# Writing out the steady-state loop of a software-pipelined two-layer graph network

### What is the reference?

```python
h = jnp.maximum(_layernorm(x), 0.0)
x = x + _L0_gnn_ref(h, adj, ...)
h = jnp.maximum(_layernorm(x), 0.0)
x = x + _L1_gnn_ref(h, nodemask, adj, ...)

# _L0_gnn_ref
Q, K, V = h @ Wq.T, h @ Wk.T, h @ Wv.T
alpha = softmax(Q @ K.T / sqrt(128) + (adj == 0) * -1e9)
H = alpha @ V
h = _layernorm(_swish(H), ln1_w, ln1_b) @ W1.T + b1
h = _layernorm(_swish(h), ln2_w, ln2_b) @ W2.T + b2
return _layernorm(h, lnf_w, lnf_b)

# _L1_gnn_ref, the direction that this input uses
h = node @ W_loop.T
g = h @ Wg_loop.T
vals = (h + b_loop) * sigmoid(g + bg_loop)
out = (adj == 1).T @ vals
return relu(out)
```

### Which lines change?

The loop is replaced by straight code for all steps: every address and every count is now a constant. The eleven semaphore increments per step are dropped, as they stood only beside waits on registers. The operations, their order on each engine and the semaphores between engines are the same. The calls below that are not shown whole differ only in the one line.

```diff
--- before.py
+++ after.py
@@ -254,31 +254,22 @@
 
         def run(engine, step, stages):
 
-
-            first_looped = -(-(max(stages.values()) + SLOTS) // SLOTS) * SLOTS
-            for i in range(first_looped):
+            for i in range(G + max(stages.values())):
                 step(i, i % SLOTS)
-            with engine.Fori(first_looped, G - SLOTS + 1, SLOTS) as i:
-                for u in range(SLOTS):
-                    step(i + u, u)
-            for i in range(G, G + max(stages.values())):
-                step(i, i % SLOTS)
 
         def stage(name, work, i, u):
 
             g = i - SKEW[name]
-            if not isinstance(i, int) or 0 <= g < G:
+            if 0 <= g < G:
                 work(g, (u - SKEW[name]) % SLOTS)
 
         def first(name, i):
 
-            return isinstance(i, int) and i == SKEW[name]
+            return i == SKEW[name]
 
         def wait(engine, semaphore, count):
 
-            if not isinstance(count, int):
-                engine.wait_ge(semaphore, count)
-            elif count > 0:
+            if count > 0:
                 engine.wait_ge(semaphore, min(count, G))
 
         def graph(tensor, g, width):
@@ -440,14 +431,12 @@
 
             def add_bias(g, s):
                 wait(pool, norm_done["0"], g + 1)
-                pool.sem_inc(waits_taken, 1)
                 nc.gpsimd.tensor_tensor(tiles(graph(x_all, g, W)), tiles(graph(x_all, g, W)),
                                         lnf_b.unsqueeze(1).to_broadcast([P, T, D]), ALU.add).then_inc(x_plus_b_ready, 1)
 
             def residual(g, s):
                 wait(pool, x_plus_b_ready, g + 1)
                 wait(pool, norm_done["f"], g + 1)
-                pool.sem_inc(waits_taken, 1)
                 nc.gpsimd.tensor_tensor(tiles(graph(x2_all, g, W)), lnf[s][:, :, :], tiles(graph(x_all, g, W)), ALU.add).then_inc(x2_ready, 1)
 
             def step(i, u):
@@ -510,7 +499,6 @@
             def norm0(g, s):
                 wait(act, transposed["0"], g - 1)
                 wait(act, shift_done, g + 1)
-                act.sem_inc(waits_taken, 1)
                 for t in range(T):
                     last = nc.scalar.activation(xn0[s][:, t, :], graph(x_all, g * T + t, D), ACT.Identity,
                                                 bias=shift[s][:, t:t + 1], scale=rstd["0"][s][:, t:t + 1])
@@ -680,7 +666,6 @@
             def mean_variance(n, g, s):
                 wait(dve, norm_done[n], g - 1)
                 wait(dve, stats_done[n], g + 1)
-                dve.sem_inc(waits_taken, 1)
                 for t in range(T):
                     last = v.bn_aggr(mean_var[n][s][:, t, :], stats[n][s][:, t, :])
                 last.then_inc(mean_var_done[n], 1)
@@ -783,7 +767,7 @@
                                        ALU.add, ALU.mult).then_inc(vals_ready, 1)
 
             def add_messages(g, s):
-                if not isinstance(g, int) or g >= SLOTS:
+                if g >= SLOTS:
                     dve.wait_ge(result_out[s], results_out(g, s))
                 wait(dve, aggregated, g + 1)
                 v.scalar_tensor_tensor(result[s][:, :, :], tiles(ps_t2out[:, 0:W]), 0.0, tiles(graph(x2_all, g, W)),
@@ -1089,12 +1073,12 @@
 
 def graphs_in(g, s):
 
-    return 16 * (g // SLOTS + 1) if isinstance(g, int) else (g - s) * (16 // SLOTS) + 16
+    return 16 * (g // SLOTS + 1)
 
 
 def results_out(g, s):
 
-    return 16 * (g // SLOTS) if isinstance(g, int) else (g - s) * (16 // SLOTS)
+    return 16 * (g // SLOTS)
 
 
 
```

### What did one profiled run look like?

One profiled execution on the slowest core, in us unless ns is written; L12 is line 12 of the kernel. 1 busy time (PEld: TensorE's weight loads), 2 busy tenths in 40 slices (PEclk: granted clock), 3 DMA queues, 4 the chain that ended last, 5 costly groups with the idle time before them and its releaser, 6 DMA issues. The chain is left out here.

```text
span 262.8 us, 8237 instructions
## 1 busy us (share of the span) xinstructions
PE 238.3 (91%) x1713; PEld 217.7 (83%) x1713; DVE 233.9 (89%) x1138; ACT 217.7 (83%) x648; POOL 225.1 (86%) x460
## 2 busy tenths in 40 slices
PE   1896799989999999999999999999999999978683
PEld 0685688889898999999999998999989999967562
DVE  2549788999999999999999999999999999999752
ACT  3478888889898899898989898999998998876561
POOL 4622799999999999999999999999999998898630
PEclk9999999999999999999999999999999999999998
DMA  5612232211123222222212122223211200000011
GB/s 188 172 60 61 64 86 89 64 46 55 58 73 85 80 80 80 64 76 79 79 43 80 58 80 80 80 80 80 79 41 60 60 21 20 22 31 33 22 58 46
DMA packets 14422, 17.81 MB, mean 68 GB/s; under 512 B 1728, under 2 KB 10048, under 8 KB 14400
## 3 DMA queue, kind: packets, MB, share of 16 engines
q1 hardware_dynamic: 13824, 16.78, 22.0%
q10 hardware_dynamic: 576, 0.79, 0.8%
HBM read 13.37 MB, written 4.19 MB: 67 GB/s over the span
## 5 line engine op out<-in xcount | busy, mean ns | idle before, releaser
L396 POOL TENSOR_TENSOR rstd<-var_eps,minus_half 128x2 f32<-128x2 f32 x128 | 92.2, 728 | 1.5
L596 ACT ACTIVATE prob<-mask,neg_max 128x256 f32<-128x256 f32 x64 | 32.0, 502 | 15.2 <-DVE neg_max L759 14.8
L390 POOL TENSOR_TENSOR var_eps<-mean_var,eps 128x2 f32<-128x2 f32 x128 | 27.3, 213 | 16.3 <-DVE mean_var L685 13.8
L402 POOL TENSOR_TENSOR xn<-s,rstd 128x256 f32<-128x256 f32 x64 | 39.2, 613 | 1.5
L972 PEld LDWEIGHTS ps_attn<-qkv,probT 128*128 128x128 f32 x256 | 33.5, 192 | 1.7 <-ACT probT L563 0.2
L1006 PE MATMUL ps_t2out<-vals,edges 128*128 128x128 f32 x256 | 33.9, 276 | 0.8 <-DVE result L789 0.8
L677 DVE BATCH_NORM_STATS2 stats<-x_all 128x6 f32 (+1 forms) x128 | 30.4, 278 | 4.3 <-DMA x_all<-in_x 4.3
L972 PE MATMUL ps_attn<-qkv,probT 128*128 128x128 f32 x256 | 33.8, 275 | 0.0
L945 PE MATMUL ps_scores<-hT,qkv 128*128 128x256 f32 x128 | 33.8, 388 | 0.0
L929 PE MATMUL ps_rel<-relW,h2T 128*128 128x256 f32 x128 | 32.9, 379 | 0.0
L685 DVE BATCH_NORM_AGGREGATE mean_var<-stats 128x2 f32<-128x6 f32 x256 | 31.1, 162 | 1.5 <-issue 0.2
(11 more groups left out here) (95 smaller groups left out, 650.9 us busy)
## 6 DMA issues: line engine op xcount, KB each, us to landing
adj_all<-in_adj SPq DMA_DIRECT2D x32, 256.0 KB, 2.7
x_all<-in_x SPq DMA_DIRECT2D x32, 128.0 KB, 2.1
out<-result SPq DMA_DIRECT2D x32, 128.0 KB, 1.7
square<-in_square ACTq DMA_DIRECT2D x1, 320.0 KB, 3.7
rows<-in_rows ACTq DMA_DIRECT2D x1, 256.0 KB, 3.8
square<-in_square ACTq DMA_DIRECT2D x1, 192.0 KB, 3.0
columns<-in_columns ACTq DMA_DIRECT2D x1, 3.0 KB, 3.5
```

What stands on the lines that cost most here:

```text
L390: nc.gpsimd.tensor_tensor(var_eps[n][s][:, :], mean_var[n][s][:, :, 1], eps[:, :], ALU.add).then_inc(eps_added[n], 1)
L396: nc.gpsimd.tensor_tensor(rstd[n][s][:, :], var_eps[n][s][:, :], minus_half[:, :], ALU.pow).then_inc(rstd_done[n], 1)
L402: nc.gpsimd.tensor_tensor(to[s][:, :, :], source[s][:, :, :], rstd[n][s][:, :].unsqueeze(2).to_broadcast([P, T, D]), ALU.mult).then_inc(no ...
L596: last = nc.scalar.activation(prob[s][:, t, :], mask[s][:, t, :], ACT.Exp, bias=neg_max[s][:, t:t + 1], scale=-1.0, accum_out=prob_sum[s][ ...
```

### How fast was the old version?

| | |
|---|---|
| median of 3 runs | 264.17 us (263.54 to 264.94) |
| span of the profiled execution | 262.8 us |
| busy PE / PE weight load | 238.3 / 217.7 us |
| busy DVE / POOL / ACT | 233.9 / 225.1 / 217.7 us |
| instructions | 8237 |
| mean granted TensorE clock | 0.996 |
| instruction-fetch DMA, two queues | 22 packets, 0.23 MB |

### What was predicted before the run?

The prediction took PE, DVE and POOL as nearly full in twenty looped iterations, so only gaps between operations could go: 264.17 us less 2.7 us at ten turn-arounds gives 261.5 us, range 258.6 to 264.2.

### What happened to the run time?

The edit saved 1.0% of the run time.

The changed kernel takes 260.96 us (260.63 to 261.62, 4 runs) against 263.86 us before in the same comparison: a ratio of 0.990, with a 95% interval of 0.9856 to 0.9944, or 2.9 us. The span of the profiled execution fell from 262.8 to 259.8 us. The forecast was 261.5 us.

The account below looks back on a forecast made before the run.

Parts of the forecast that it names:

- The direction and the time: Whole kernel: faster, from 264.17 to 261.5 us, about 2.7 us saved at the loop's turn-arounds; chance of faster 0.70.
- The step that GpSimd's turn-around costs by itself: Where a trip turns, POOL's norm 1 epsilon starts after 0.31 us waiting for nothing shown; PE then sits 0.27 us.
- The size per trip and the number of trips: Looped steady stretch: the slower iteration loses 0.27 us of PE wait, over ten trips about 2.7 us.
- the bound of 3.5 us: Looped steady stretch: most saving possible, if each of ten trips got back the whole 0.35 us between its two iterations.
- Increments hidden: Eleven semaphore increments an iteration: most expected to be hidden, because their engines issue ahead; no size given.
- The rival that fetching straight code stalls an engine: Eighteen to twenty more straight iterations on five engines: fetching stalls one by 0.25 us an iteration, 266.5 us; slower 0.08.
- The rival that GpSimd and VectorE slide into one another: Steady stretch: POOL and DVE, 98% busy, lose half the saving, 263 us and above; within 0.5% 0.22.

### Why was the prediction right, and where it was not?

**The direction and the time: right.** The forecast was 261.5 us, with the whole saving of 2.7 us at the loop's turn-arounds, the places where a trip of two steps ends and the next begins; measured were 260.96 us and 2.9 us. In the trip shown two steps went from 14.43 to 14.06 us.

**The main cause is two turn-arounds together, GpSimd's and VectorE's.** With the hardware loop on those two engines alone and straight code on the others, the kernel took 264.04 us, a ratio of 1.0005 to the kernel before (0.9977 to 1.0033): all of the price is back. With the loop on GpSimd alone it took 261.52 us, and with the loop on the four others 262.05 us, and in both TensorE's steps took 14.06 us for two in the steady stretch. TensorE's loop is not needed for the loss.

**How the price comes about.** The last operation of GpSimd's step waits for a variance from VectorE; the lead is how long before that operation the variance ends. Where it was 0.84 us, GpSimd turned around without idling; where it was 0.15 us, the next operation came 0.50 us after the last began instead of 0.15 us, and GpSimd idled 0.3 us. This held in every steady trip of the four kernels with GpSimd looped over bodies of two steps. Straight code with the same short lead goes on in 0.15 us (once in the changed kernel, at 172 us, it took 0.43 us; what held it there was not found). The reading that fits is that a turn-around costs only where the sequencer, which does the branch, was held at a wait just before it, and is free behind queued operations; the sequencer itself is not in the profile. In the kernel before, the lead was short at each turn from 88 to 175 us. GpSimd and TensorE were both close to full, so the 0.36 us passed on to VectorE's result and to TensorE.

**What makes the lead short.** In nearly every steady step VectorE's first activation product and GpSimd's bias addition start together, and one of the two is stretched. Between 70 and 205 us of the seven kernels with straight code or bodies of two steps, VectorE's product took 1.03 us instead of 0.41 us in 48 steps, and the lead was at most 0.2 us in all of them; where it took 0.41 us, the lead was 0.71 to 0.85 us in 75 steps of 85, and in the ten others GpSimd's addition had begun some 0.86 us ahead of the product. A stretch of VectorE is thus one source of the short lead, by how the two go together in the traces; no run changed it alone. With GpSimd straight and the others looped, VectorE's product took 0.41 us in every step from 85 to 204 us, and from 95 us on no lead was short. That VectorE's own 0.19 us at its turn is what brings the short lead back to GpSimd's turns is argued from the runs that loop one side only. Why the pattern settles as it does was not shown, and starting GpSimd's loop one step later (263.8 us, ratio 0.9973) moved it in a way that nothing had foretold: from 96 us on every second turn was free.

**The step that GpSimd's turn-around costs by itself: wrong.** The prediction read POOL's 0.31 us ahead of its first operation as the place where the trip turns, which is so, and took it for the price of turning, which it is only in company: with the loop on GpSimd alone, GpSimd idled at two turns, and TensorE's steps stayed at 7.03 us.

**The size per trip and the number of trips: both off, and they cancelled.** The prediction took 0.27 us (the wait seen at TensorE's weight load) for ten trips. A trip gave back 0.35 us on average: from 88.31 to 174.75 us six trips took 14.41 us each, against 14.06 us. The faster step of the pair was not at its floor either: by TensorE's transposes the steps took 7.13 and 7.30 us and both went to 7.03 us. The prediction had read 6.98 us for the faster one and 14.31 us for the trip, from a group of matmuls that began at 149.82 us with seven records where the others have eight. No record is missing: that timeline starts at 150 us and leaves out the first matmul, which had ended by then. In a timeline from 149 us the group has all eight:

```profile
149.70 1.06 PE L1006 MATMUL ps_t2out<-vals,edges 128*128 128x128 f32 x8
```

So the steps were 7.10 and 7.33 us, the trip 14.43 us, and the difference between its steps 0.23 us and not the 0.35 us from which the bound of 3.5 us was worked out. And GpSimd idled in the steady loop at seven turns, not ten (the eighth such wait of the list lies in the drain, at 229.53 us): 7 x 0.35 = 2.4 us. The rest of the 2.9 us was not traced to single turns. That the forecast 2.7 us lies this near is luck.

**Increments hidden: right, as far as 1% goes.** Straight code with the eleven semaphore increments a step put back took 262.38 us, ratio 0.9923 to the kernel before, within the interval of the change (0.9856 to 0.9944). Register addresses, counts and waits were no cost either: in bodies of six to ten steps, the steps away from the turns took 7.03 us with all of them in.

**The rival that fetching straight code stalls an engine (266.5 us): wrong here.** After the change 45 instruction packets are fetched instead of 22, and TensorE is busy for 40.00 of 40 us; the 0.25 us a step that this rival put on it rested on no row. What stalled was the branch back over a long body: with six to ten steps in a trip each turn cost VectorE or GpSimd about 3 us and the kernel took 273.48 us. The Trainium skill, Runtime: NRT & Kernel Launch, Instruction fetch mechanics, says both, that straight code streams ahead and that a branch out of the two pages held waits for its fetch. The steady stretch of the change and the turns of 2.97 to 3.13 us agree with it, though that fetches filled those 3 us was not measured apart.

**The rival that GpSimd and VectorE slide into one another: wrong.** They are fuller after (39.69 and 39.76 us of 40) than before (39.34 and 38.91), and TensorE sets the pace at 7.03 us a step, at a granted clock of 1.00. That is also why no more came out: with GpSimd straight and the rest looped, and with everything straight, the steady step is the same 7.03 us.

### What carries over to other kernels?

A gap marked "issue" at the first operation of a loop body is the place of a turn-around, but not yet its price: look at what the last operation of the body waited for, and how long before it that came. If the engine is held at a wait just ahead of the branch, write the loop out. Moving an operation that waits for nothing late to the end of the body follows from the same reading, but was not tried. Lengthening the body to have fewer turns can be worse than the loop as it was: here it added 9.4 us.

### What did the runs show of the hardware?

VectorE and GpSimd slow one another down. VectorE's first activation product (L755) and GpSimd's bias addition (L434) begin within 0.03 us of one another in nearly every steady step. Timeline after, two steps in succession:

```profile
141.28 1.02 DVE L755 SCALAR_TENSOR_TENSOR s<-th,attn 128x256 f32<-128x256 f32 x1
141.30 0.72 POOL L434 TENSOR_TENSOR x_all<-x_all,rows 128x256 f32<-128x256 f32 x1
...
148.45 0.41 DVE L755 SCALAR_TENSOR_TENSOR s<-th,attn 128x256 f32<-128x256 f32 x1
148.46 0.99 POOL L434 TENSOR_TENSOR x_all<-x_all,rows 128x256 f32<-128x256 f32 x1
```

In one step VectorE takes 1.02 us and GpSimd 0.72, in the next VectorE 0.41 and GpSimd 0.99: one of them is stretched. Apart from one another neither is: at the end of the same trace VectorE's product takes 0.41 us (203.86 us) and GpSimd's addition 0.74 us (204.81 us). They need not take turns. With GpSimd straight and the others looped, GpSimd is the stretched one in every step from 92 to 204 us, as here:

```profile
140.93 0.41 DVE L774 SCALAR_TENSOR_TENSOR s<-th,attn 128x256 f32<-128x256 f32 x1
140.95 0.98 POOL L448 TENSOR_TENSOR x_all<-x_all,rows 128x256 f32<-128x256 f32 x1
```

The Trainium skill, GPSIMD Engine Reference, Specifications, says that the two share SBUF interfaces and contend when VectorE has two SBUF inputs, as this product has; the durations together and apart agree.
